# Adjacency blocks of 512 by 512 in place of 1024 by 1024, with a band of kept blocks, in a four-layer graph kernel

**Profile.** One profiled execution on the slowest core, in us unless ns is written; L12 is line 12 of the kernel. 1 busy time (PEld: TensorE's weight loads), 2 busy tenths in 40 slices (PEclk: granted clock), 3 DMA queues, 4 the chain that ended last, 5 costly groups with the idle time before them and its releaser, 6 DMA issues.

```text
span 2680.0 us, 24125 instructions
## 1 busy us (share of the span) xinstructions
PE 2370.3 (88%) x8714; PEld 983.9 (37%) x8714; DVE 1038.3 (39%) x1231; ACT 1600.4 (60%) x1312; POOL 95.1 (4%) x188
## 2 busy tenths in 40 slices
PE   1446776889999999999999999999999998999995
PEld 0111222223444444444444433444444343444332
DVE  6899999999311111331001132220120234423323
ACT  5777777787566753766676323344344565656762
POOL 3000000000000000000000130000000110000000
PEclk9957877899999999999999999999999999999997
DMA  9999999999988888988888697666656775668871
GB/s 356 421 422 421 421 421 420 421 421 400 418 306 301 300 302 314 422 323 334 340 331 329 232 415 289 226 216 240 231 214 241 261 303 218 264 237 322 338 308 41
DMA packets 126574, 853.55 MB, mean 318 GB/s; under 512 B 22272, under 2 KB 22432, under 8 KB 23024
## 3 DMA queue, kind: packets, MB, share of 16 engines
q1 hardware_dynamic: 125344, 851.53, 81.8%
q0 software_dynamic: 1104, 0.41, 0.1%
HBM read 849.78 MB, written 2.10 MB: 318 GB/s over the span
## 4 chain that ended last, share of the span: by engine, by line
PE 65%; DVE 25%; DMA 3%; ACT 3%; issue 3%; SPq 1%; DVEq 1%; ACTq 0%; POOL 0%
PE odd L543 21%; PE even L543 20%; DVE ring L1005 19%; PE even L535 6%; PE tail L580 6%; DMA ring<-in_adj_t 3%; PE mid L535 2%; PE mid L774 2%; DVE v L1005 2%; PE tail L535 2%; ACT signs L840 1%; PE odd L580 1%; DVE stat L1005 1%; PE mid L573 1%; PE mid L776 1%
## 5 line engine op out<-in xcount | busy, mean ns | idle before, releaser
L840 ACT ACTIVATE signs<-ring 128x2048 f16<-128x2048 f32 x512 | 958.6, 1904 | 388.3 <-PE tail L580 198.2
L1005 DVE TENSOR_TENSOR ring<-ring 128x2048 f32<-128x2048 f32 x248 | 568.4, 2292 | 50.6 <-DMA ring<-in_adj_t 29.8
L543 PE MATMUL odd<-ring,X 128*128 128x512 f32 x1344 | 581.8, 592 | 0.0
L543 PE MATMUL even<-ring,X 128*128 128x512 f32 x1280 | 557.0, 595 | 2.5 <-DVE X L1005 2.5
L535 PE MATMUL even<-ring,X 128*64 128x512 f32 x2304 | 551.3, 620 | 3.0 <-DMA ring<-in_adj_t 1.5
L846 ACT ACTIVATE signs<-ring 128x2048 f16<-128x2048 f32 x256 | 488.7, 1909 | 18.8 <-issue 0.4
L543 PEld LDWEIGHTS odd<-ring,X 128*128 128x128 f32 x1344 | 254.6, 190 | 315.2 <-issue 313.2
L543 PEld LDWEIGHTS even<-ring,X 128*128 128x128 f32 x1280 | 243.3, 191 | 305.0 <-issue 303.4
L561 PE MATMUL odd<-signs,ones_h 128*32 128x512 f16 x1024 | 121.3, 486 | 196.7 <-ACT signs L840 196.6
L535 PEld LDWEIGHTS even<-ring,X 128*64 128x64 f32 x2304 | 156.4, 141 | 297.3 <-issue 291.1
L1005 DVE TENSOR_TENSOR U<-odd,PT 64x512 f32<-64x512 f32 x10 | 6.9, 686 | 528.9 <-PE odd L543 528.9
(11 more groups left out here) (171 smaller groups left out, 1266.6 us busy)
## 6 DMA issues: line engine op xcount, KB each, us to landing
ring<-in_adj_t SPq DMA_DIRECT2D x808, 1024.0 KB, 7.7
X<-in_x SPq DMA_DIRECT2D x1, 2048.0 KB, 22.7
out_y<-X SPq DMA_DIRECT2D x8, 256.0 KB, 7.6
w_edge<-in_wihe POOLq DMA_DIRECT2D x1, 96.0 KB, 8.3
w_rest<-in_wihn POOLq DMA_DIRECT2D x1, 48.0 KB, 9.2
v<-in_bihe POOLq DMA_DIRECT2D x3, 0.8 KB, 9.5
v<-in_bihn POOLq DMA_DIRECT2D x3, 0.8 KB, 9.2
v<-in_bhhe POOLq DMA_DIRECT2D x3, 0.5 KB, 9.0
```

Of the source, the lines that this page charges most:

```text
L543: last = nc.tensor.matmul(into[:, h * HALF:h * HALF + HALF], X[:, k_tile + kk, :], src[:, kk, h * HALF:h * HALF + HALF], start=first and k ...
L840: nc.scalar.activation(signs[:, (SIGN_NO[t] - 1) % SIGN_SLOTS, :, :], ring[:, SLOT[t], :, :], ACT.Sign)\
L1005: return do(*operands)
```

**Old kernel.**

| profiled execution | |
|---|---|
| span | 2680.0 us |
| TensorE matmul busy | 2370.3 us, 88% |
| VectorE busy | 1038.3 us, 39% |
| ScalarE busy | 1600.4 us, 60% |
| read from HBM | 849.78 MB, 808 tiles of 1 MB |
| last block product of sweep 5 ends | at 2627.0 us of the span |

**Task.**

```python
x = layernorm(x + (dinv[:, None] * (adj + I) * dinv[None, :] @ x) @ W0)   # dinv from row sums of adj + I
x = layernorm(x + 1 - 0.1 * x - 0.01 * sum(x * (adj @ x), axis=1))
h = relu(((adj + I) @ x) @ W2.T + b2);  x = layernorm(x + h / (norm(h) + 1e-7))
# layer 3, with A = adj without its diagonal, d = its diagonal:
plus, minus = (A > 0) @ x, (A < 0) @ x
att = softmax(where(A > 0, e_plus, where(A < 0, e_minus, -9e15)))         # e from plus @ W, minus @ W and a
y = d * gru_e([plus, minus], x) + d * gru_n((att * A) @ (x @ W), x)
x = layernorm(x + y)
```

**Modification.** Blocks are 512 x 512, one tile each, so there are 16 rows of blocks. In sweep 1 the diagonal block and the three blocks right of it stay in the ring until layer 0's input for their column is there. Sweeps 2 to 4 cut the layers another way near the diagonal, with more alone and fewer pair tiles (the order of visits gives the counts). A chain is run for each row of 512, 48 in all instead of 24, in two turning banks, and the part of the pair sums that belongs to the newer layer is copied while the chain waits for a root. The sign sums have two banks. The partial sums PT lie in ring slots that sweep 1 uses first. In the cells the gates' bias is added by VectorE as it reads the sums from PSUM, in place of a matmul against ones; the zero columns of the gate weights are gone. The 840 loads replace 808.

```diff
-ROWS = 8
-SB = N // ROWS
-Q = 4
-KK = SB // P // Q
-G = SB // P
+ROWS = 16
+RB = N // ROWS
+KK = RB // P
+G = RB // P
 TILES = N // P
-HALF = 512
+BAND = 3
...
-SLOTS = 14
-ACC_SLOT = 13
+SLOTS = 17
+ACC_SLOT = 12
+PT_SLOT = 13
...
+LEFT_BANKS = 5
+KEPT_AT = 3
...
+LAST_ROWS = [0, 1, 14, 2, 13, 3, 12, 4, 11, 5, 10, 6, 9, 7, 8, 15]
...
     for r in range(ROWS):
-        for c in range(r + 1, ROWS):
+        for c in range(ROWS - 1, r + BAND, -1):
             visit(1, r, c, "scan1")
         for c in range(r):
             visit(1, r, c, "scan1")
-        visit(1, r, r, "keep", 0)
-    visit(2, 4, 5, "alone", 0)
-    visit(2, 6, 7, "alone", 0)
-    for r in range(5, -1, -1):
-        for c in range(ROWS - 1, r, -1):
-            if (r, c) != (4, 5):
-                visit(2, r, c, "pair")
-    visit(3, 4, 5, "alone", 1)
-    visit(3, 6, 7, "alone", 1)
-    visit(3, 0, 0, "alone", 1)
-    visit(3, 1, 1, "alone", 1)
-    visit(3, 2, 2, "alone", 1)
+        for c in range(min(r + BAND, ROWS - 1), r - 1, -1):
+            visit(1, r, c, "keep", 0)
+    for c in range(BAND + 1, ROWS):
+        visit(2, 0, c, "alone", 0)
+    for r in range(ROWS - BAND - 2, 0, -1):
+        for c in range(ROWS - 1, r + BAND, -1):
+            visit(2, r, c, "pair")
+    for c in [0] + list(range(2, ROWS)) + [1]:
+        visit(3, 0, c, "alone", 1)
     for r in range(1, ROWS):
-        if r >= 3:
-            visit(3, r, r, "alone", 1)
-        for c in range(r):
+        for c in range(r - 1, min(r + BAND, ROWS - 1) + 1):
+            visit(3, r, c, "alone", 1)
+        for c in range(r - 1):
             visit(3, r, c, "pair")
-    for r in (6, 5, 7, 4, 3, 2):
-        visit(4, r, r, "alone", 2)
-    visit(4, 6, 7, "pair")
-    visit(4, 5, 7, "pair")
-    visit(4, 1, 1, "alone", 2)
-    visit(4, 5, 6, "pair")
-    visit(4, 0, 0, "alone", 2)
-    for r in range(4, -1, -1):
-        for c in range(ROWS - 1, r, -1):
+    for c in range(7):
+        visit(4, 0, c, "alone", 2)
+    for c in (14, 15):
+        visit(4, 15, c, "alone", 2)
+    for c in (13, 14, 15):
+        visit(4, 14, c, "alone", 2)
+    for c in range(7, ROWS):
+        visit(4, 0, c, "alone", 2)
+    for r in range(ROWS - 3, 0, -1):
+        for c in (r - 1, r, r + 1):
+            visit(4, r, c, "alone", 2)
+        for c in range(ROWS - 1, r + 1, -1):
             visit(4, r, c, "pair")
-    for r, cols in LAST_ROWS:
-        for c in cols:
+    for r in LAST_ROWS:
+        for c in ([0] + list(range(2, ROWS)) + [1] if r == 0 else range(min(r + 1, ROWS - 1) + 1)):
             visit(5, r, c, "last", 3)
...
+CHAINS = ([(2, 15), (2, 14), (2, 13), (2, 12), (2, 11), (2, 10), (2, 9), (2, 0)]
+          + [(2, r) for r in range(8, 0, -1)] + [(3, r) for r in range(ROWS)]
+          + [(4, 15), (4, 14), (4, 13), (4, 12), (4, 11), (4, 10), (4, 9), (4, 0)]
+          + [(4, r) for r in range(8, 0, -1)])
+TURN_AFTER = {}
+for _i, _n in enumerate((0, 1, 2, 5)):
+    TURN_AFTER[KEPT_LAST_AT + _n] = CHAINS[_i]
+for _key in CHAINS[4:]:
+    if _key in LAST_PAIR:
+        TURN_AFTER[LAST_PAIR[_key] + 1] = _key
+    elif _key in ((2, 0), (4, 0)):
+        TURN_AFTER[LAST_PAIR[_key[0], 9] + 3] = _key
+    else:
+        TURN_AFTER[max(v.n for v in VISITS if (v.sweep, v.row, v.kind) == _key + ("alone",)) + 1] = _key
...
+        if v.kind == "keep":
+            until = (v.col + 1) * ROWS + KEPT_AT + 1 if v.col < ROWS - 1 else KEPT_LAST_AT
+        allowed = [s for s, at in free_from.items() if at <= v.n
+                   and (s < PT_SLOT or until <= min((s - PT_SLOT + 1) * 4 * ROWS + KEPT_AT + 1, KEPT_LAST_AT - 1))]
+        s = min(allowed, key=lambda s: (free_from[s], s))
...
+def kept_rows(col):
+    return list(range(col, max(col - BAND, 0) - 1, -1))
...
+        banks = [ctx.enter_context(nc.psum_tensor(f"bank{n}", [P, RB], F32)) for n in range(8)]
+        left_of_row = {r: banks[r % LEFT_BANKS] for r in range(ROWS)}
+        count_sums = (banks[5], banks[6])
+        misc = banks[7]
+        turned_deg = misc[:, 0:G]
+        turned_cnt = misc[:, 2 * G:3 * G]
+        score_ps = misc[:, D:D + 2]
+        pair_sums = (banks[1], banks[2])
+        sign_sums = (banks[3], banks[4])
...
+        gate_sums = (banks[5], banks[6])
...
-            def product_alone(src, layer, k_tile, into, first):
+            def arrived(n):
+                pe.wait_ge(loaded[SLOT[n]], 16 * FILL[n])
+                if n in FIX_NO:
+                    pe.wait_ge(fixed, FIX_NO[n])
+            def product_alone(src, layer, col, into, first):
                 c = layer % 2 * D
                 for kk in range(KK):
-                    for h in range(2):
-                        last = nc.tensor.matmul(into[h * D:h * D + D, :], X[:, k_tile + kk, c:c + D],
-                                                src[:, kk, h * HALF:h * HALF + HALF],
-                                                start=first and kk == 0, stop=False, skip_group_check=True)
+                    h = kk % 2 * D
+                    last = nc.tensor.matmul(into[h:h + D, :], X[:, col * G + kk, c:c + D], src[:, kk, :],
+                                            start=first and kk < 2, stop=False, skip_group_check=True)
                 return last
-            def product_pair(src, k_tile, into, first):
-                for h in range(2):
-                    for kk in range(KK):
-                        last = nc.tensor.matmul(into[:, h * HALF:h * HALF + HALF], X[:, k_tile + kk, :],
-                                                src[:, kk, h * HALF:h * HALF + HALF],
-                                                start=first and kk == 0, stop=False, skip_group_check=True)
+            def product_pair(src, col, into, first):
+                for kk in range(KK):
+                    last = nc.tensor.matmul(into[:, :], X[:, col * G + kk, :], src[:, kk, :],
+                                            start=first and kk == 0, stop=False, skip_group_check=True)
                 return last
...
+            def kept_column(col):
+                pe.wait_ge(x_made[0], col + 1)
+                if col:
+                    add_own(col, left_of_row[col])
+                for r in kept_rows(col):
+                    n = visit_at(1, r, col)
+                    arrived(n)
+                    product_alone(tile_of(n), 0, col, left_of_row[r], r == 0 and col == 0).then_inc(pe_used, 1)
+                if col == 0:
+                    add_own(col, left_of_row[col])
...
+            def turn_if_due(n):
+                key = TURN_AFTER.get(n)
+                if key is None:
                     return
-                sweep, row = TURN_AFTER[n, q]
-                c = CHAINS.index((sweep, row))
-                pe.wait_ge(u_made, c + 1)
-                if c:
-                    pe.wait_ge(t_read, c)
-                src = U[:, :] if (sweep, row) in PAIR_ROWS or c == 0 else PT[:, row, :]
-                turn_sums(src, turn_by[sweep]).then_inc(t_ready, 1)
+                sweep, row = key
+                c = CHAINS.index(key)
+                if key in PAIR_ROWS:
+                    pe.wait_ge(pair_added, PAIR_ROWS.index(key) + 1)
+                elif key in CHAINS[:4]:
+                    pe.wait_ge(left_evicted, LEFT_ROWS.index(row) + 1)
+                else:
+                    group = max(ALONE_NO[u.n] for u in VISITS if (u.sweep, u.row, u.kind) == (sweep, row, "alone"))
+                    pe.wait_ge(alone_added, group + 1)
+                if c == 1:
+                    pe.wait_ge(cnt_read, ROWS)
+                if c >= 2:
+                    pe.wait_ge(t_read, c - 1)
+                turn_sums(turned_by_chain[c % 2], PT[:, row, :], turn_by[sweep]).then_inc(t_ready, 1)
...
             def cell_gates(p):
-                r = LAST_ROWS[p][0]
+                r = LAST_ROWS[p]
+                if p == 0:
+                    pe.wait_ge(alone_added, len(ALONE))
                 pe.wait_ge(et_copied, p + 1)
                 for g in range(G):
-                    bank = mid[:, g % 2 * HALF:g % 2 * HALF + HALF]
-                    if g >= 2:
-                        pe.wait_ge(gates_read, p * G + g - 1)
-                    nc.tensor.matmul(bank, ET[:, g, :], w_rest[:, :], start=True, stop=False)
-                    nc.tensor.matmul(bank, ones16[0:2 * CQ + 2, :], gate_b16[:, :], start=False, stop=False)
-                    nc.tensor.matmul(bank[:, 0:4 * D], ST[:, r, g * P:g * P + P], w_edge[:, :], start=False, stop=True)\
-                        .then_inc(gates_made, 1)
+                    n = p * G + g
+                    into = gate_sums[n % 2]
+                    if n >= 2:
+                        pe.wait_ge(gates_read, n - 1)
+                    nc.tensor.matmul(into[:, 0:3 * D], ST[:, r, g * P:g * P + P], w_edge[:, :],
+                                     start=True, stop=False, skip_group_check=True)
+                    nc.tensor.matmul(into[:, D:8 * D], ET[:, g, :], w_rest[:, :],
```

(242 more changed lines are left out.)

906 lines of the change are left out of this document (369 added, 537 removed).

**Effect.** The kernel now needs 3.5% more time.

The changed kernel takes 2777.55 us (median of four runs, 2774.33 to 2783.12) where the kernel before takes 2683.67 in the same rounds: ratio 1.0353, 95% interval 1.0335 to 1.0371, so 94 us slower. The profiled execution spans 2780.2 us against 2680.0.

What follows compares the result with a forecast made beforehand. It took transfers and VectorE to bound sweep 1 and TensorE to bound everything after 700 us. Its terms, -108 + 55 - 41 - 20 + 24 + 15 + 25, sum to -50, giving 2632 us, range 2565 to 2700.

Steps and rivals of the forecast that it cites:

- Sweep 1 was to become 15 us longer: Sweep 1: sixteen row ends instead of eight, fewer free slots and more TensorE work in late rows, put at +15 us.
- 55 for more tiles: Sweep 5: alone-and-sign tiles grow from 144 to 165 at 2.63 us each, +55 us.
- 41 saved in the cells: Sweep 5's cells: bias matmul (24.7 us) and parts of the w_rest and w_edge matmuls (about 8 us each) go, -41 us.
- near its limit in this stage: Sweep 1: transfers run at 421 GB/s and VectorE is busy 92 of 100 us, while TensorE has slack.
- The prediction's own sentence on how it might end slower: Openings of sweeps 2-4 and sweep 1: VectorE's chains and kept tiles cost 140 us, not 40; 2730 us; chance slower 0.16.
- 108 us less products: Sweeps 2 to 4: TensorE's products fall from 1363 to 1255 us with fewer pair and more alone tiles, -108 us.
- 24 for more chains: TensorE: the 24 further chains cost up to 1.09 us of turning each, about +24 us.
- 25 for waits at their openings: Openings of sweeps 2 and 4: short rows make TensorE wait in order for VectorE's chains, +25 us.
- The tail was put at -20: Last row's tail, 53 us before: covers half as many rows, about -20 us.

**Why the prediction was wrong.**

It forecast 2632 us, 50 us faster; the kernel is 94 us slower, at 2777.55. Two terms of its sum failed. Sweep 1 was to become 15 us longer and became 72 us longer. Sweep 5 was to become 14 us longer (55 for more tiles, less 41 saved in the cells) and became 109 us longer.

**Main cause: sweep 1 runs out of slots.** This is the largest part that one run shows: 56 of the 94 us. The prediction gave the sixteen row ends of sweep 1, with fewer free slots, 15 us. The changed kernel's kept blocks, ten at most row ends where one diagonal block of four tiles was held before, stay in the ring until TensorE, in its own order, reaches their column. It does so four tiles into the row that follows the column's own, one to four rows after the block was read. Until then new tiles have nowhere to land: the transfers stand at 0 GB/s for some 5 us at a time, and VectorE, which the prediction rightly saw near its limit in this stage, waits 77.3 us for tiles instead of 4.3. With the kept blocks' slots given up at once, and every product still made at its place (but from x instead of the block, so that layer 0 of these blocks is not computed), that wait is 1.2 us, the fold of the last row's sums starts at 678.4 us instead of 734.8, and the kernel takes 2721.3 us. With one kept block beside the diagonal in place of three, sweep 1 is as quick (674.1 us), but the layer-0 products of 27 tiles move out of it to where TensorE is busy, and the kernel takes 2759.9 us. The Trainium skill ("Perfetto Trace Analysis", Optimization Strategy) says that the same gap, repeated on the engine that should be saturated, can mean there is no room for the next tile; this trace agrees, with the gaps on the transfers and 101 waits of VectorE behind them.

The prediction's own sentence on how it might end slower named this, held tiles that starve sweep 1, beside VectorE's chains, at 140 us together. The mechanism was seen; the step that failed is its size. What could have been counted is the number of free slots at a row end: 16 slots less ten held, less those that PT takes from the fifth row on, leaves six, then five, four and three, where the kernel before always had nine. At 2.49 us a tile, four slots are 10 us of transfers. In the row end at 583 us the held ones come free only after the turn of the row sums (3.6 us), four tiles' products and counts (10.9 us, 588.1 to 599.0) and the kept column's products (7.0 us).

The 15 us were to cover row ends, fewer slots and TensorE's added work together. With no slots held, the last fold still comes 15 us later than in the kernel before: row ends and added work take the whole term, and it had nothing left for the slots.

**Sweep 5's tiles cost more than the rows of before said.** The prediction priced 165 tiles at 2.63 us each, from blocks of four; the count was right, the price was not. Blocks of one tile make TensorE go from a product by x to a sign product and back at every tile, and the pitch is 2.84 us without any wait. Putting only this order into the kernel before, for 128 of its 144 tiles, made that kernel 20 us slower (2703.24 against 2683.3). For 165 tiles 0.19 us each are 32 us by the pitch. Grouping the products by up to four in the changed kernel brought back the old 10.57 us for four where a group was whole, but only 7 us of the kernel's time (2770.06), since rows and cells break the groups and TensorE then waits more for signs.

Added up from start to start on TensorE, the tiles of sweep 5 take 385 us before and 484 after, all other matmuls there 115 and 110, and idle time 21 and 37. So the tiles cost 99 us more where 55 were counted, the cells save 6 where 41 were counted, and 16 us of waits come on top: 95 us above the forecast.

**The cells saved 6 us in place of 41.** The bias matmul and the zero columns did leave. But turning a row's sums takes four matmuls whatever the row's length, and there are twice as many rows: by the groups, turning went from 10.1 to 20.4 us, and scoring, with as many matmuls as before, from 16.3 to 19.9, so all cells' TensorE work fell from 168 to 142 us only. About half of that fall lies in the tail, where TensorE's busy time goes from 21.1 to 9.2 us: with one row of sixteen behind the last tile instead of one of eight, part of the cells' work moves from the tail into sweep 5, and the prediction took the shorter tail as a gain without adding that work. The waits come on top. Before TensorE can turn a row's sums, VectorE must have finished the cell before it. Ahead of the longest of these waits (9.0 us, to 2652.3) VectorE waits 3.7 us for ScalarE and then works at that cell's small operations from 2639.2 to 2652.2; ahead of another (2.07 us, to 2607.8) it waits 1.7 us for a square root that stands behind a sign and a table load. TensorE's waits for VectorE in sweep 5 of the changed kernel:

```profile
PE bank L603 <- DVE ring L981: 28.1, 8, 9.0
```

and windows of sweep 5, before and then after (columns: length, busy us of TensorE, of its weight loads, VectorE, ScalarE, GpSimd, granted clock, DMA share, GB/s):

```profile
2106.00:2627.00 521.00, 500.30 (x2242) 210.74 (x2240) 171.59 (x362) 342.16 (x308) 35.85 (x65) 0.98 0.74 284
```

```profile
2117.10:2747.10 630.00, 593.39 (x2529) 218.39 (x2528) 281.90 (x807) 382.05 (x286) 29.69 (x61) 0.95 0.73 272
```

TensorE idles 37 us instead of 21, and the mean granted clock falls from 0.98 to 0.95. After such a wait the products run slower as well: behind the turn at 2607.8 us of the changed kernel, ahead of which TensorE had idled 2.07 us, the timeline shows a product by x at half its pace, and the next one at full pace again (granted clock 0.56 of full speed from 2608.0 to 2615.7 us, so mostly 1.2 GHz, and 0.99 from there to 2626.0, so 2.4 GHz):

```profile
2610.30 3.68 PE L565 MATMUL bank<-ring,X 128*64 128x512 f32 x8
...
2615.73 1.95 PE L565 MATMUL bank<-ring,X 128*64 128x512 f32 x8
```

The 12 us by which the tiles exceed the forecast beyond the 32 of the order are probably products at this lower clock. That, and the share of cells and waits, is read from the traces; no run took them away.

**What held.** Sweeps 2 to 4 were put at 108 us less products, against 24 for more chains and 25 for waits at their openings: -59. From the last fold of sweep 1 to the first product of sweep 5 they are 61 us shorter, with 16 tiles before the first pair instead of 12. The agreement is in part luck: the 25 us were to be waits for VectorE's chains, and in this stretch TensorE waits 5 us for VectorE; ahead of sign products it waits 34 us, where the kernel before waited 19. The tail was put at -20 and is 53.0 us before, 33.1 after. Summed, the failed terms are 57 us in sweep 1 and 95 in sweep 5; less the 2 us by which sweeps 2 to 4 beat their forecast, they make up the 150 us between the forecast and the traces.

**What to carry to other kernels.**

When a change keeps data on the chip to save work later, count the free buffers at the moment when most are held, and the time until the engine that frees them gets there in its own order; compare that with what the transfers would bring in the same time. A price read from a block of several tiles holds for that order only: if the change cuts the block, price the new order too. Per-row costs must be multiplied by the new number of rows before a smaller row is counted as a gain, and work that leaves a shorter tail must be added to the stage that takes it over.

**What the runs showed of the hardware.**

Alternating f32 products of 64 weight columns with f16 products of 128 costs about 0.19 us for each pair of changes: 2.84 us a tile alternating, 2.645 in fours, in two kernels with different banks and slots. The profile books no wait for it; it is seen only in the distance from start to start (1.87 us for the four f32 products of a tile, 0.97 for its four f16 products, where fours have 1.755 and 0.89).

A table load of ScalarE took 1283 ns in every case, and there are two for each row of cells, 34 in the changed kernel against 18.
